# An RWKV layer on eight cores: attention's gates on GpSimd, the transposes of z on the DMA engines

**Profiler page.** One profiled execution on the slowest core, in us unless ns is written; L12 is line 12 of the kernel. 1 busy time (PEld: TensorE's weight loads), 2 busy tenths in 40 slices (PEclk: granted clock), 3 DMA queues, 4 the chain that ended last, 5 costly groups with the idle time before them and its releaser, 6 DMA issues.

```text
span 1352.7 us, 19264 instructions; the slowest of 8 cores (1343.0 to 1352.7 us)
## 1 busy us (share of the span) xinstructions
PE 1209.8 (89%) x5904; PEld 551.6 (41%) x5904; DVE 1007.5 (74%) x1579; ACT 695.5 (51%) x1012; POOL 143.2 (11%) x348
## 2 busy tenths in 40 slices
PE   1899878799999988889999997988999998796998
PEld 1344334244444433334444442433444444342443
DVE  2667898966666799895667689897666678989653
ACT  4756536365576634437655763524666565363531
POOL 5520000011010101000110100101001100010100
PEclk9999999899999998989999998998999999898999
DMA  7993000003200000001230000000212000000011
GB/s 142 195 166 61 1 1 1 1 1 125 94 32 0 2 1 1 0 1 47 79 126 1 1 1 1 1 0 1 94 71 87 0 1 1 1 1 1 1 63 63
DMA packets 17811, 49.59 MB, mean 37 GB/s; under 512 B 2224, under 2 KB 2352, under 8 KB 17712
## 3 DMA queue, kind: packets, MB, share of 16 engines
q0 software_dynamic: 8064, 14.68, 7.2%
q1 hardware_dynamic: 9216, 33.56, 7.1%
q10 hardware_dynamic: 432, 0.12, 0.0%
HBM read 46.26 MB, written 16.78 MB: 47 GB/s over the span
## 4 chain that ended last, share of the span: by engine, by line
PE 61%; DVE 19%; issue 9%; ACT 5%; DMA 3%; POOL 2%; DVEq 1%; ACTq 0%; POOLq 0%
PE G L277 20%; PE G L279 20%; PE G L262 19%; DVE S L453 6%; DVE E L459 3%; DVE E L429 3%; PE Tp L244 3%; DMA fwvt_s<-fwvt 3%; DVE D L445 2%; ACT ztm L503 2%; ACT X L533 1%; ACT E L557 1%; DVE E L422 1%; DMA two_s<-two 1%; DVE small L458 1%
## 5 line engine op out<-in xcount | busy, mean ns | idle before, releaser
L367 DVE SCALAR_TENSOR_TENSOR X<-zfm,small,X 128x512 bf16<-128x512 bf16 x448 | 323.7, 745 | 49.1 <-ACT X L533 48.7
L533 ACT ACTIVATE X<-zfm,sml_s 128x512 bf16<-128x512 bf16 x448 | 293.1, 711 | 0.0
L262 PE MATMUL G<-X,fwkt_s 128*128 128x512 bf16 x1024 | 234.5, 382 | 3.6 <-DVE X L367 3.0
L503 ACT ACTIVATE ztm<-R,small 128x1024 bf16<-128x1024 f32 x96 | 118.7, 1237 | 161.1 <-POOL small L645 161.1
L277 PE MATMUL G<-fwvt_s,E 128*128 128x512 bf16 x512 | 195.1, 381 | 1.0 <-DMA fwvt_s<-fwvt 1.0
L279 PE MATMUL G<-fwvt_s,E 128*128 128x512 bf16 x512 | 194.9, 381 | 0.0
L279 PE MATMUL G<-fwrt_s,X 128*128 128x512 bf16 x512 | 194.1, 379 | 0.0
L277 PE MATMUL G<-fwrt_s,X 128*128 128x512 bf16 x512 | 194.0, 379 | 0.0
L262 PE MATMUL G<-X,wrt_s 128*128 128x512 bf16 x512 | 131.4, 403 | 48.4 <-DVE E L422 48.4
L386 DVE SCALAR_TENSOR_TENSOR E<-E,G 128x1024 f32<-128x1024 f32 x64 | 78.1, 1220 | 101.6 <-PE G L279 101.4
L262 PEld LDWEIGHTS G<-X,fwkt_s 128*128 128x128 bf16 x1024 | 98.8, 98 | 118.1 <-issue 9.0
(11 more groups left out here) (55 smaller groups left out, 1267.1 us busy)
## 6 DMA issues: line engine op xcount, KB each, us to landing
R<-x SPq DMA_DIRECT2D x32, 512.0 KB, 3.6
out<-R SPq DMA_DIRECT2D x32, 512.0 KB, 2.7
fwkt_s<-fwkt POOLq DMA_DIRECT2D x8, 256.0 KB, 5.6
fwrt_s<-fwrt POOLq DMA_DIRECT2D x8, 256.0 KB, 20.6
fwvt_s<-fwvt POOLq DMA_DIRECT2D x8, 256.0 KB, 30.4
wkt_s<-wkt POOLq DMA_DIRECT2D x8, 256.0 KB, 15.9
wvt_s<-wvt POOLq DMA_DIRECT2D x8, 256.0 KB, 24.6
wrt_s<-wrt POOLq DMA_DIRECT2D x8, 256.0 KB, 33.3
```

The lines of the kernel that those rows point to most:

```text
L262: last = t_.matmul(bank(f), w3[name][:, j, 128 * cc:128 * (cc + 1)], x[:, cc, :], start=cc == 0, stop=cc == 7)
L367: v.scalar_tensor_tensor(x, z3[seq_of(p)][:, cc, 0:BLK], omu_ap(p, m, cc), x, ALU.mult, ALU.add).then_inc(vX, 1)
L503: s_.activation(ztm[n % 2][:], rtile(p, t), AF.Identity, bias=rn[n % 4][:, 1:2], scale=rn[n % 4][:, 0:1]).then_inc(aN, 1)
L533: s_.activation(xslot(p, m)[:, cc, :], z3[seq_of(p)][:, cc, 1:BLK + 1], AF.Identity, scale=mu_ap(p, m, cc)).then_inc(aM, 1)
```

**Starting point.**

| What | Value |
|---|---|
| Measured time, median of 3 | 1356.36 us |
| Profiled execution, its own time | 1354.22 us |
| Its span on the slowest core, core 1 | 1352.7 us |
| TensorE matmul busy | 1209.8 us, 89% |
| VectorE busy | 1007.5 us, 74% |
| ScalarE busy | 695.5 us, 51% |
| GpSimd busy | 143.2 us, 11% |
| Mean granted TensorE clock of that core | 0.971 |

**Computes.**

```
x = x + 0.5 * ffn(LN(x), first);  x = x + attn(LN(x));  x = x + 0.5 * ffn(LN(x), second)

ffn(z):   r = sigmoid(mix_r(z) @ Wr);  k = relu(mix_k(z) @ Wk)^2;  return r * (k @ Wv)
attn(z):  k, v = mix(z) @ Wk.T, mix(z) @ Wv.T;  r = sigmoid(mix(z) @ Wr.T)
          for each token:                       # by head: 16 heads of 64 channels
              num = sa + exp(u + k) * v;  den = sb + sum over head of exp(u + k)
              sa  = ew * sa + exp(k) * v;  sb  = ew * sb + sum over head of exp(k)
          return (r * num / den) @ Wo.T
mix(z) = mu * z + (1 - mu) * prev(z)
both ffn calls use the same weights
```

**Patch.** In attention, 1 + tanh(r/2) and its product with 1/den are made by GpSimd in SBUF, in four tiles that lie in the mix buffer which the k stage has emptied; ScalarE writes its tanh there and no longer in PSUM. VectorE multiplies numerator and gate in one instruction. exp(k)*v and the numerator stay in the v chunk's bank. The mixes for the next phase move out of that loop: the first set goes between the output tiles, half of the second set into the next phase's k stage. The r chunks run two ahead of the v chunks, and the first two output tiles run their first six channel chunks before the last two. TensorE's transposes, Tp, the copies of Tp and the identity matrix go; SP issues one DMA transpose for each token tile instead. Stores of the output and loads of x past the first blocks move from SP's queue to GpSimd's. At the start the weight loads are ordered differently, and the constants come from SP's queue. The mix buffers take turns in a new order (`slot_no`).

```diff
+LEAD = 16
+def vr_fill():                      # r0 r1 v0 r2 v1 r3 ... v5 r7 v6 v7
-    zfm = [sb(f"zfm{s}", [128, 8 * (BLK + 1)], BF16) for s in range(2)]
+    zfm = [sb(f"zfm{s}", [128, 8 * (LEAD + BLK)], BF16) for s in range(2)]
-    Tp = ps("Tp", [128, C], BF16)
+    def slot_no(p, m):
+        return (mix_no(p) + m + attn_no(p)) % 3
+    def gate(p, j):
+        o = BLK * (j % 4)
+        return X[slot_no(p, 0)][:].bitcast(F32)[:, o:o + BLK]
+    rden = ztm[0][:].bitcast(F32)
...
 TensorE
-                if j % 2 == 1 and 0 < p < NPH - 1:
-                    transposes(p + 1, j // 2)
+            for ccs in (range(0, 6), range(6, 8)):
+                for t in range(2):
...
+                    for cc in ccs:
+                        t_.wait_ge(vG, 8 * ai + cc + 1)
+                        last = o_pair(f, t, cc)
...
 VectorE, attention
+            def gated(j):
+                v.wait_ge(gQ, 8 * ai + j + 1)
+                v.wait_ge(vNu, 8 * ai + j + 1)
+                v.tensor_mul(gj(j), vbank(p, j), gate(p, j)).then_inc(vG, 1)
+            def ekv(j):
+                v.wait_ge(sAv, 8 * ai + j + 1)
+                v.tensor_mul(vbank(p, j), ek(j), vbank(p, j)).then_inc(vEv, 1)
+            ekv(0)
             for j in range(8):
-                v.tensor_mul(ek(j), ek(j), bank(f0 + 2 * j)).then_inc(vEv, 1)
-                mix(q, 0, j)
+                n = vbank(p, j)
                 v.tensor_copy(S[:, 0:1], cj)
+                if j > 0:
+                    gated(j - 1)
-                v.tensor_tensor_scan(sy, ewb, ek(j), cj, ALU.mult,
+                v.tensor_tensor_scan(sy, ewb, n, cj, ALU.mult,
                                      ALU.add).then_inc(vSc, 1)
-                if j > 0:
-                    gate(j - 1)
+                if j < 7:
+                    ekv(j + 1)
                 v.tensor_copy(cj, S[:, BLK:BLK + 1])
-                v.scalar_tensor_tensor(ek(j), ek(j), eu, sx, ALU.mult,
+                v.scalar_tensor_tensor(n, n, eu, sx, ALU.mult,
                                        ALU.add).then_inc(vNu, 1)
-                v.tensor_mul(ek(j), ek(j), D[:]).then_inc(vNr, 1)
+            mix(q, 0, 0)
+            mix(q, 0, 1)
             for t in range(4):
-                mix(q, 1, 2 * t)
                 v.tensor_add(rtile(p, t), rtile(p, t),
                              banks(f0 + 16 + 2 * t)).then_inc(vR, 1)
-                mix(q, 1, 2 * t + 1)
-                stats(nx, t)
+                if t < 3:
+                    mix(q, 0, 2 * t + 2)
+                    mix(q, 0, 2 * t + 3)
+                if t > 0:
+                    stats(nx, t - 1)
+            stats(nx, 3)
+            for cc in range(4):
+                mix(q, 1, cc)
...
 GpSimd, attention
+                for j in range(8):
+                    g.wait_ge(aTa, 8 * ai + j + 1)
+                    g.tensor_scalar(gate(p, j), gate(p, j), 1.0, None,
+                                    ALU.add).then_inc(gOne, 1)
+                    if j == 0:
+                        g.wait_ge(vDs, 4 * (ai + 1))
+                    g.wait_ge(gOne, 8 * ai + j + 1)
+                    g.tensor_mul(gate(p, j), gate(p, j),
+                                 rden).then_inc(gQ, 1)
...
+                g.dma_start(out_d[rows(p, t), :],
+                            rtile(p, t)).then_inc(sStore[s][t], 16)
...
+                    g.dma_start(rtile(p, t),
+                                x_d[rows(p + 2, t), :]).then_inc(sLoad[s][t],
+                                                                 16)
...
 SP
+            y.wait_ge(aN, n + 1)
+            y.dma_start_transpose(
+                z3[seq_of(p)][:, :, LEAD + 128 * t:LEAD + 128 * (t + 1)],
+                ztm[n % 2][:]).then_inc(sT[n % 2], 16)
```

More of the change, by code:

```diff
@@ L2 @@
 import numpy as np
-import ml_dtypes
 import concourse.bass as bass
@@ L62, in fill_no @@
     return sum(n_fill(q) for q in range(p))
+def vr_fill():
+    order = ["r0", "r1"]
+    for j in range(8):
+        order.append(f"v{j}")
+        if j < 6:
+            order.append(f"r{j + 2}")
+    return order
+VR = vr_fill()
 def from_load(p):
@@ L76, in _build_nc @@
            for n in WNAMES}
-    idf_d = nc.dram_tensor("idf", [128, 128], BF16, kind="ExternalInput").ap()
     two_d = nc.dram_tensor("two", [128, 128], F32, kind="ExternalInput").ap()
@@ L101, in _build_nc @@
     S = sb("S", [128, BLK + 1], F32)
-    idb = sb("idb", [128, 128], BF16)
     two = sb("two_s", [128, 128], F32)
@@ L111, in _build_nc @@
     scar = [small[:, 107 + 9 * s:116 + 9 * s] for s in range(2)]
-    zl_all = sb("zlast", [128, 48], BF16)
-    zlast = [zl_all[:, 8 * k:8 * k + 8] for k in range(6)]
     G = [ps(f"G{k}", [128, 2 * BLK], F32) for k in range(RING // 2)]
-    Tp = ps("Tp", [128, C], BF16)
     D = ps("D", [128, BLK], F32)
@@ L151, in rtile, with rows, vbank, rbank @@
         return R[seq_of(p)][:, C * t:C * (t + 1)]
+    def slot_no(p, m):
+        return (mix_no(p) + m + attn_no(p)) % 3
     def xslot(p, m):
-        return X[(mix_no(p) + m) % 3][:].rearrange("p (cc t) -> p cc t", cc=8)
+        return X[slot_no(p, m)][:].rearrange("p (cc t) -> p cc t", cc=8)
+    def gate(p, j):
+        o = BLK * (j % 4)
+        return X[slot_no(p, 0)][:].bitcast(F32)[:, o:o + BLK]
+    def rows(p, t):
+        o = SEQ * seq_of(p) + BLK * block_of(p) + 128 * t
+        return slice(o, o + 128)
+    rden = ztm[0][:].bitcast(F32)
+    def vbank(p, j):
+        return bank(fill_no(p) + 8 + VR.index(f"v{j}"))
+    def rbank(p, j):
+        return bank(fill_no(p) + 8 + VR.index(f"r{j}"))
     sW = {n: [sem(f"w_{n}{k}") for k in range(8)] for n in WNAMES}
@@ L159, in _build_nc @@
     sLoad = [[sem(f"load{s}{t}") for t in range(4)] for s in range(2)]
+    sFirst = [[sem(f"first{s}{t}") for t in range(4)] for s in range(2)]
     sStore = [[sem(f"store{s}{t}") for t in range(4)] for s in range(2)]
@@ L162, in _build_nc @@
     sDec = sem("decay")
-    sT = sem("z_transposed")
+    sT = [sem("z_transposed_even"), sem("z_transposed_odd")]
     sK = sem("k_chunk")
@@ L176, in _build_nc @@
     aN = sem("z_normed")
-    aZ = sem("z_evicted")
+    aZ = sem("z_before")
     aM = sem("mu_z")
@@ L190, in _build_nc @@
     vNu = sem("num")
-    vNr = sem("num_over_den")
     vG = sem("g")
@@ L195, in _build_nc @@
     gR = sem("rstd")
+    gOne = sem("tanh_and_one")
+    gQ = sem("gate_over_den")
     def emptied():
@@ L203, in emptied @@
             if is_attn(p):
-                for j in range(8):
-                    out += [(vEv, 8 * ai + j + 1), (vG, 8 * ai + j + 1)]
+                for name in VR:
+                    j = int(name[1])
+                    out.append((vG if name[0] == "v" else aTa, 8 * ai + j + 1))
                 for t in range(4):
@@ L216, in used @@
     def used():
-        out = []
+        out, last = {}, {}
         for p in range(NPH):
             fi, ai = ffn_no(p), attn_no(p)
-            out.append((sK, 8 * p + 8))
             if is_attn(p):
-                out += [(sAv, 8 * ai + 8), (sAr, 8 * ai + 8)]
+                by = [(vG, 8 * ai + 8), (sAv, 8 * ai + 8), (sAr, 8 * ai + 8)]
             else:
-                out.append((sR, 4 * fi + 4))
+                by = [(sK, 8 * p + 8), (sR, 4 * fi + 4)]
+            for m in range(n_mix(p)):
+                out[p, m] = last.get(slot_no(p, m))
+                last[slot_no(p, m)] = by[m]
         return out
@@ L234, in bank_free @@
                 t_.wait_ge(*EMPTIED[f - RING])
[L236 to L246, removed]
         def weight_ready(p, name, k):
@@ L264, in chunk, with token_tile @@
             return last
-        def token_tile(p, t, f, lhs, name, ready=None):
+        def token_tile(p, t, f, lhs, name):
             bank_free(f)
@@ L273, in token_tile @@
                     weight_ready(p, name, cc)
-                if ready is not None:
-                    t_.wait_ge(ready[0], ready[1] + cc + 1)
                 a = lhs(cc)
@@ L299, in ffn @@
                 if t == 0:
-                    if p == 0:
-                        for u in range(4):
-                            transposes(1, u)
                     t_.wait_ge(vKa, 8 * fi + 8)
@@ L308, in attn, with o_pair @@
             f0, ai = fill_no(p) + 8, attn_no(p)
-            k_stage(p, "wkt")
-            for j in range(8):
-                chunk(p, 1, "wvt", j, f0 + 2 * j).then_inc(sAv, 1)
-                if j == 0:
+            def o_pair(f, t, cc):
+                a = gj(cc)[:, 128 * t:128 * (t + 1)]
+                t_.matmul(bank(f), a, w3["wot"][:, cc, 0:512],
+                          start=cc == 0, stop=cc == 7)
+                return t_.matmul(bank(f + 1), a, w3["wot"][:, cc, 512:1024],
+                                 start=cc == 0, stop=cc == 7)
@@ L313, in attn @@
+            k_stage(p, "wkt")
+            for i, name in enumerate(VR):
+                j = int(name[1])
+                if name[0] == "v":
+                    chunk(p, 1, "wvt", j, f0 + i).then_inc(sAv, 1)
```

(223 more changed lines are left out.)

**Forecast.** Attention was taken as bound by VectorE and ffn by TensorE; 72 us off eight attention phases and 29 us off 16 ffn phases made 1356 - 101 = 1255 us, with a range of 1210 to 1330 us.

**Effect.** New time over old: 1.0305, so slower.

The changed kernel is slower: 1397.36 us median of 4 runs (1391.97 to 1402.65), a ratio of 1.0305 to the kernel before, 95% interval 1.0247 to 1.0364. Comparisons here leave out executions in which one die ran at a lower granted clock than the other. The profiled execution took 1391.97 us with a span of 1390.4 us.

A forecast was written before the change was run, and what follows sets the result against it.

The forecast's parts named there:

- The start I leave as it is: At the kernel's start, before the steady phases: no gain or loss was put down.
- four fit under a k stage of 14 us: Attention's k stage, about 14 us: four DMA transposes in a row fit if each takes under some 4 us.
- The way to the other side: All 24 phases: transposes of 10 us delay mixes and ScalarE's tanh, some 8 us lost each, 1447 us; slower's chance 0.14.
- 72 us from attention: Eight attention phases: about 9 us less each, from VectorE's work per chunk and a k stage without transposes.
- GpSimd's two instructions: Attention's chunk loop: GpSimd has 4 us for both per chunk, taken as enough without a row that prices them.
- 29 us from 16 ffn phases without transposes: The 16 ffn phases: TensorE saves 4 x 0.45 = 1.8 us in each, 29 us together.

**Why the prediction was wrong.**

The prediction was 1255 us, 101 us less than before (1210 to 1330 us); the kernel took 1397.36 us, 41 us more. The main cause is the start. The change transposes the first eight token tiles by DMA while the weights are being loaded, and next to those loads six of the eight transposes took 20 to 30 us, where one without other traffic takes 3 us. TensorE's third phase begins 81.3 us later (211.3 us for 130.0 us). With only these eight tiles transposed on TensorE again, the kernel took 1321.5 us, 76 us less than the changed one. With the transposes left on DMA, but each batch of weight loads held until the transposes ahead of it had landed, it took 1350.25 us in a single execution; in that run a transpose without other traffic took 3.06 us and one beside the weights 26.3 us.

The trace of before held the warning. Its page has the DMA engines at 7 to 9 tenths in the first three slices of 34 us, and on its chain of waits a piece of the third ffn weight, for which TensorE waited, landed at 65 us:

```profile
DMA  7993000003200000001230000000212000000011
30.68 34.27 DMA fwvt_s<-fwvt
```

- **"The start I leave as it is": wrong, and the step that failed.** The prediction put nothing down for the start. It judged a transpose by a plain load that lands in 3.6 us in the steady state, and asked only whether four fit under a k stage of 14 us. A transpose issued at the start shares the engines with x and the weights. By the Trainium skill, "DMA: Bandwidth & Descriptors", section "Issuing engines are not separate DMA queues", transfers issued from SP and GpSimd run on the same 16 DMA engines and interleave; the trace agrees, with 3.06 us alone and 26.3 us beside the weights.
- **The way to the other side: the right agent in the wrong place.** The prediction's case for a slower kernel, at a chance of 0.14, was 10 us for each transpose and some 8 us lost in all 24 phases, 1447 us. Over the run a transpose took 3.0 us (median) and 7 us at most after the start; nearly the whole loss to slow transposes lies in the first eight.
- **72 us from attention: right, a little small.** The prediction took 9 us off each of eight attention phases, most of it from VectorE's loop over the chunks. The loop's pitch fell from 4.61 to 3.46 us, by 1.15 us where 1.1 was counted, and the eight phases together from 601.1 to 517.6 us, by 83.5 us. GpSimd's two instructions take 1490 and 1268 ns, 2.76 us of a pitch of 3.46 us, so they fit, as assumed; the mix on VectorE stayed at 748 ns (745).
- **29 us from 16 ffn phases without transposes: wrong in sign.** Phases that handle no reloaded x gained 2.3 us each (43.7 to 41.4 us; 1.8 was forecast). But the moved stores and loads of x were not priced at all. On GpSimd they stand in one program with 1/sqrt of the variance, and each tile's load is issued after the 1/sqrt of the tile ahead, which needs that tile's load: about 9.2 us for each tile where TensorE needs 7. The three groups of four phases lost 34.7 us, part of it as idling of TensorE and part as matmuls at a lower clock behind the waits (in one phase 6.9 and 5 us). With the load issued ahead of the 1/sqrt, and nothing else altered, the kernel took some 31 us less (1361.3 to 1366.8 us).
- **What remains.** With the first eight tiles on TensorE and the load ahead of the 1/sqrt the kernel took 1291.2 us, 4.9% less than before, against 1255 us forecast. Its groups of four ffn phases still take 177 to 180 us, where four phases of 41.4 us would be 166; that is the largest part of the difference. Stores and loads put back on SP's queue did not change that (180 to 181 us); by the trace they then delay the transposes in SP's order. Whether the wait for the reloaded tiles can be taken away with the DMA transposes kept was not tried.

The split by phases was needed to see this: attention's gain and the start's loss nearly cancel (-83.5 and +81.3 us), and the total, 41 us more, is close to the loss in the ffn phases alone, so that the total by itself points to the wrong part.

**What to carry to other kernels.**

Price a transfer by what else is on the DMA engines at the moment it is issued: a DMA transpose that costs TensorE nothing between phases can be the longest wait of the kernel while weights load, so let TensorE do those few, or let the loads wait. When DMAs move to another engine's queue, read that engine's program in order: a wait for a store or a load holds up the small computation behind it, and a computation in front of the load closes a chain. Split a changed span by phases before naming a cause.

**What the runs showed of the hardware.**

- A DMA transpose of 128x1024 in bf16 (256 KB) lands in 3.0 us when alone, where a plain load of a 512 KB tile of x takes 3.6 to 4.4 us, and in up to 30 us beside the weight loads. The Trainium skill, "Advanced Engine Details and Errata", section "X-Bar Transpose (TRN2)", says that transposing DMAs are as fast as regular ones; no run here isolates a regular DMA of the same 256 KB. On SP's queue at the start x, plain loads of twice the bytes, took 9.2 us and the transposes 22.8 us (medians), though not beside the same weights throughout.
- The page counts 103,456 packets under 512 B, where it counted 2,224 before: about 1,054 for each of 96 transposes. From 110 to 145 us, beside the attention weights, the DMA queue of the transposes moved 2,922 packets and that of the weights 2,973, and the weights' packets took 91.8% of the 16 engines' time (packets, MB, share; q0 carries the weights):

```profile
q0 software_dynamic: 2973, 5.40, 91.8%
q1 hardware_dynamic: 2922, 0.72, 16.8%
```

Nearly one packet for one, with 0.72 MB against 5.40 MB: many small packets in turn with larger ones of the weights would explain the factor of eight. Whether it is the number of packets or the bytes was not tried.

- TensorE's clock fell behind its waits. In the phase from 753.7 us of the changed kernel matmuls came 0.43 us apart instead of 0.22 us in stretches behind waits of 3.4 and 3.5 us, and the granted clock of the phase was 0.90; in the phases without such waits it was 1.00.
- The end of the kernel is longer when the last store is GpSimd's. From the end of VectorE's last residual to the end of the span it was 10.5 us, 3.1 us in the kernel before and in the run that put the stores back on SP's queue. The store itself landed 7 us before the end; what fills that time is open.
